# A one-core decoder layer: early rows ahead of the experts' weights, 71 tiles, rebuilt pads, tables and tail

**Profiler page.** The page is one execution under the profiler, slowest core; times in us unless marked ns, Lnnn a source line. Parts: engine busy times, 40 slices in busy tenths (PEclk is TensorE's granted clock), DMA queues, the critical chain, the costliest instruction groups (busy, mean ns, idle before and its releaser), DMA issues.

```text
span 796.7 us, 19065 instructions
## 1 busy us (share of the span) xinstructions
PE 703.1 (88%) x5538; PEld 589.7 (74%) x5539; DVE 535.0 (67%) x1460; ACT 366.1 (46%) x832; POOL 335.3 (42%) x482
## 2 busy tenths in 40 slices
PE   3268989999999999999999997579999999996765
PEld 2156768888888888888887886558888888875654
DVE  2136468877778778877677687767777777763664
ACT  2156485566565665566654552214434444431110
POOL 4231234554455444554424436504444444444340
PEclk9679899999999999999999999979999999996899
DMA  8700001111111111110111245624433333324663
GB/s 298 255 21 10 11 33 48 42 59 33 59 40 46 46 46 46 39 59 19 40 47 41 57 157 179 192 73 144 132 89 100 105 100 95 102 67 147 185 184 118
DMA packets 49139, 70.95 MB, mean 89 GB/s; under 512 B 5797, under 2 KB 32175, under 8 KB 49104
## 3 DMA queue, kind: packets, MB, share of 16 engines
q1 hardware_dynamic: 34848, 44.23, 18.8%
q0 software_dynamic: 6576, 16.95, 5.8%
q10 hardware_dynamic: 7680, 9.32, 3.2%
HBM read 44.09 MB, written 27.43 MB: 90 GB/s over the span
## 4 chain that ended last, share of the span: by engine, by line
PE 71%; DVE 13%; issue 5%; ACT 3%; DMA 3%; SPq 2%; POOL 2%; DVEq 0%; ACTq 0%; POOLq 0%
PE bank L1614 13%; PE bank L1103 11%; PE score_banks L1614 7%; PE bank L1094 6%; PE score_banks L1200 4%; PE score_banks L1087 4%; DVE z L1707 2%; PE bank L1111 2%; PE bank L1121 2%; PE score_banks L1232 2%; PE bank L1622 2%; DMA x_all<-in_x 2%; PE score_banks L1221 2%; PE score_banks L1637 2%; PE bank L1232 2%
## 5 line engine op out<-in xcount | busy, mean ns | idle before, releaser
L1051 POOL DMA_INDIRECT rows_out<-ek,dest_i x72 | 70.6, 980 | 111.1 <-DVE ek L2161 80.1
L908 POOL TENSOR_SCALAR var<-mv 128x2 f32<-128x2 f32 x48 | 9.2, 192 | 172.7 <-DVE mv L1701 172.5
L961 POOL DMA_INDIRECT rows_in<-xs,pos_cur x64 | 70.0, 1093 | 27.4 <-issue 22.1
L1784 DVE TENSOR_REDUCE mx<-score_banks 128x16 f32<-128x1920 f32 x32 | 69.0, 2156 | 10.8 <-PE score_banks L1200 10.8
L801 ACT ACTIVATE th<-bank 128x256 f32<-128x256 f32 x72 | 27.6, 383 | 105.2 <-PE bank L1614 105.2
L598 ACT ACTIVATE p_full<-score_banks 120x1024 f32<-120x1024 f32 x64 | 62.1, 1022 | 20.6 <-PE score_banks L1221 20.6
L2151 DVE SCALAR_TENSOR_TENSOR gate<-th,bank 128x256 f32<-128x256 f32 x72 | 30.3, 421 | 51.4 <-ACT th L801 51.4
L1094 PE MATMUL bank<-w2s_sb,sth 128*128 128x256 f32 x128 | 38.9, 457 | 27.4 <-DVE x_all L1897 21.8
L1614 PE MATMUL bank<-w_hi,xe_hi 128*128 x144 | 58.5, 406 | 1.0 <-DVE xe_lo L2139 1.0
L1103 PE MATMUL bank<-xn_hi,self_hi 128*128 128x256 f32 x180 | 55.5, 309 | 2.5 <-issue 2.5
L1614 PE MATMUL bank<-w_hi,xe_lo 128*128 x144 | 57.7, 401 | 0.0
(11 more groups left out here) (240 smaller groups left out, 2153.9 us busy)
## 6 DMA issues: line engine op xcount, KB each, us to landing
xe<-rows_in SPq DMA_DIRECT2D x72, 128.5 KB
w_raw<-rows_out SPq DMA_DIRECT2D x16, 512.0 KB, 3.7
x_all<-in_x SPq DMA_DIRECT2D x16, 256.0 KB, 2.7
w_sb<-in_w SPq DMA_DIRECT2D x1, 4096.0 KB, 18.8
x3n_rows<-x3n_t ACTq DMA_DIRECT2D x16, 256.0 KB, 2.0
w_raw<-in_w SPq DMA_DIRECT2D x2, 2048.0 KB, 9.1
out<-x_all ACTq DMA_DIRECT2D x16, 256.0 KB, 2.2
w_sb<-in_w SPq DMA_DIRECT2D x1, 2048.0 KB, 23.3
```

Source lines behind the costliest of these rows:

```text
L961: g.indirect_dma_start(out=rows_in[:], out_offset=bass.IndirectOffsetOnAxis(ap=pos_cur[:, j, k:k + 1], axis=0), in_=xs[:, j, k, :], in_off ...
L1051: g.indirect_dma_start(out=rows_out[:], out_offset=bass.IndirectOffsetOnAxis(ap=dest_i[:, s:s + 1], axis=0), in_=ey[:, s, :], in_offset=No ...
L1784: dve.tensor_reduce(mx[:, :, :, 2 * c:2 * c + 2].rearrange("p j r e -> p r j e"), SC[:, :, 0:2 * TT * S].rearrange("p r (j e s) -> p r j e ...
```

**Timings so far.**

| what | before |
|---|---|
| median of 3 runs | 799.39 us |
| profiled execution, its own time | 798.7 us |
| its span | 796.7 us |
| TensorE (PE) busy | 703.1 us (88%) |
| VectorE (DVE) busy | 535.0 us (67%) |
| ScalarE (ACT) busy | 366.1 us (46%) |
| GpSimd (POOL) busy | 335.3 us (42%) |
| chain that ended last, TensorE's share | 71% |
| mean granted TensorE clock | 0.955 |
| DMA | 70.95 MB, mean 89 GB/s |

**Task.**

```python
x = x + self_attn(layernorm(x))        # linear attention, causal, gated keys
x = x + cross_attn(layernorm(x), ctx)  # 16 heads, 120 context rows a batch
x = x + ffn(layernorm(x))

def ffn(xt):                            # xt: 4096 x 256
    scores = softmax(xt @ gate_w.T)
    top_scores, sel = top_k(scores, 2)
    # each of the 8192 (token, expert) rows, scaled by its score:
    h = silu(xe @ w1[e]) * (xe @ w3[e]);  routed = h @ w2[e]
    hs = silu(xt @ w1s) * (xt @ w3s);     out = hs @ w2s
    return out.at[token].add(routed)
```

**Modification.**

- Start: the rows of batches 2 and 3 are asked for before the experts' weights, the weights of w1 and w3 in two halves, with the context of batch 1 between them and w2. The shared expert's weights come after the rows of batch 1. The first weight casts of ScalarE wait for three loads, that is all of the experts' weights.
- Tiles: 71 instead of 72, the most that 8192 rows in 8 regions can need.
- Pads: three blocks of 128 pad rows behind each region's end as it stands after batch 14, all from SyncE's queue behind the load of w2; the scatter of batch 15 waits for them.
- Tables: running sums by one multiplication with a triangle and a reduction, one tile per partition, then two transposes on TensorE and two copies; the table for TensorE's registers is made after the others.
- Drain: the work of the last four turns and of the shared expert of batches 0 to 7 stands in another order on every engine, with two buffers for its low and high parts, and other banks.
- Tail: each fetched result has a buffer of its own (16 of 512 KB, in the freed weight buffers), so the loads wait for nothing; the shared expert alternates between two sets of banks and two buffers, and VectorE does gate and product of the next batch before the sums of the last.
- Some semaphores are merged.

The diff, cut to its core; of the lists of calls in the drain, which only change order, nothing is shown.

```diff
     IDLE_ROW = E * REGION
     ROW = D + 1
+    PAD = TT + 1
     RESULTS = B * T * TOP_K
-    EXPERT_TILES = TOP_K * NT + E
+    EXPERT_TILES = (TOP_K * B * T + E * (P - 1)) // P
+    assert EXPERT_TILES % 2 == 1
...
-        split_x = ((xn_hi, xn_lo), tuple(t[:].rearrange("p a c n -> p (a c n)").rearrange("p (c t) -> p c t", c=KC)
-                                         for t in (xe_hi, xe_lo)))
+        back_hi, back_lo = ((a, b[:].rearrange("p a c n -> p (a c n)").rearrange("p (c t) -> p c t", c=KC))
+                            for a, b in ((xn_hi, eh_hi), (xn_lo, eh_lo)))
+        room = w13_hi[:].rearrange("p e c n -> p e (c n)")
+        split_x = [(xn_hi, xn_lo)] + [tuple(room[:, e, a * KC * T:(a + 1) * KC * T].rearrange("p (c t) -> p c t", c=KC)
+                                            for a in range(2)) for e in range(E)]
+        late_sh = (sth, th)
...
-        GOT = 4
         LATE = B // 2
-        assert B % GOT == 0 and E * KC * D == HEADS * T
-        got = w2_raw[:].rearrange("p e c n -> p (e c n)").rearrange(
-            "p (g j k d) -> p g j k d", g=GOT, j=TT, k=TOP_K)
+        GOT = TT * TOP_K * D
+        assert E * KC * D == HEADS * T == 4 * GOT and E * KC * 2 * D == 8 * GOT and B == 16
+        got = [t[:].rearrange("p e c n -> p (e c n)")[:, n * GOT:(n + 1) * GOT]
+               .rearrange("p (j k d) -> p j k d", j=TT, k=TOP_K)
+               for t, m in ((w2_raw, 4), (w13_raw, 8), (w2_sb, 4)) for n in range(m)]
...
-        def pad_regions(eng, nc_eng, experts):
-
+        def pad_regions(eng, nc_eng):
             eng.wait_ge(padi_s, 1)
-            for e in experts:
-                row = nc_eng.value_load(pad_i[0:1, e:e + 1], min_val=0, max_val=IDLE_ROW)
-                eng.dma_start(rows_in[bass.ds(row, P), :], pad_rows[:]).then_inc(padded, 16)
+            for e in range(E):
+                row = nc_eng.value_load(pad_i[0:1, e:e + 1], min_val=0, max_val=IDLE_ROW - PAD * P)
+                eng.dma_start(rows_in[bass.ds(row, PAD * P), :].rearrange("(a p) d -> p a d", p=P),
+                              pad_rows[:].rearrange("p (a d) -> p a d", a=1).to_broadcast([P, PAD, ROW])).then_inc(padded, 16)
...
-            for dst, src in shared_weights:
-                sp.dma_start(dst[:], src.rearrange("(c p) n -> p c n", p=P)).then_inc(shared_in, 16)
             def load_x(b):
                 sp.wait_ge(x_in, 16 * b)
                 sp.dma_start(x_all[:, bass.ds(b * TT, TT), :], x_v[bass.ds(b, 1)].squeeze(0)).then_inc(x_in, 16)
@@ -404,14 +408,20 @@
                 sp.dma_start(ctx_sb[:], ctx_mem[bass.ds(b, 1)].squeeze(0)).then_inc(ctx_in, 16)
 
             load_x(1)
-
-            sp.dma_start(w13_sb[:], w13.rearrange("e (c p) n -> p e c n", p=P)).then_inc(exp_w_in, 16)
+            for dst, src in shared_weights:
+                sp.dma_start(dst[:], src.rearrange("(c p) n -> p c n", p=P)).then_inc(shared_in, 16)
+            load_x(2)
+            load_x(3)
+            for e in range(0, E, 4):
+                sp.dma_start(w13_sb[:, e:e + 4], w13[e:e + 4].rearrange("e (c p) n -> p e c n", p=P)).then_inc(exp_w_in, 16)
+            load_ctx(1)
             sp.dma_start(w2_sb[:], w2.rearrange("e (c p) n -> p e c n", p=P)).then_inc(exp_w_in, 16)
-            load_x(2)
-            load_ctx(1)
-            with sp.Fori(2, B - 1) as b:
-                load_x(b + 1)
+            load_x(4)
+            load_ctx(2)
+            with sp.Fori(3, B - 2) as b:
+                load_x(b + 2)
                 load_ctx(b)
+            load_ctx(B - 2)
             load_ctx(B - 1)
...
-            pad_regions(sp, nc.sync, range(0, E // 2))
             sp.dma_start(w2_raw[:], w2.rearrange("e (c p) n -> p e c n", p=P)).then_inc(raw_in[3], 16)
+            pad_regions(sp, nc.sync)
 
             sp.wait_ge(scattered, 16 * B * TT * TOP_K)
             sp.wait_ge(padded, 16 * E)
...
-            sp.wait_ge(ey_out[0], 8 * EXPERT_TILES)
-            sp.wait_ge(ey_out[1], 8 * EXPERT_TILES)
-            def load_got(n, b):
-                if n >= GOT:
-                    sp.wait_ge(sum1_s, max(n // 2 - 1, 0))
-                    sp.wait_ge(fin_s, n - GOT + 1)
-                sp.dma_start(got[:, n % GOT], got_v[b]).then_inc(got_in[n % GOT], 16)
-
-            for k in range(LATE):
-                load_got(2 * k, k)
-                load_got(2 * k + 1, B - LATE + k)
+            load_tile(EXPERT_TILES - 1, 0)
+
+            sp.wait_ge(ey_out[0], 8 * (EXPERT_TILES + 1))
+            sp.wait_ge(ey_out[1], 8 * (EXPERT_TILES - 1))
+            for k in range(B // 2):
+                sp.dma_start(got[k], got_v[k]).then_inc(got_in[k], 16)
+                sp.dma_start(got[B // 2 + k], got_v[B // 2 + k]).then_inc(got_in[k], 16)
...
-                    act.wait_ge(exp_w_in, 32)
+                    act.wait_ge(exp_w_in, 48)
...
+            pool.wait_ge(padded, 16 * E)
             scatter(15)
...
+            def turn_tables(bank):
+                pe.wait_ge(tab_step, 11)
+                for k in range(2):
+                    i = pe.transpose(bank[0:1, k * P:(k + 1) * P], tile_er[:, k:k + 1], ident[:])
+                i.then_inc(tab_p, 1)
...
             for k in range(LATE):
                 b = B - LATE + k
-                after(pe, su_s, b)
-                shared_up(b, 0, A, *split_x[k % 2])
+                pe.wait_ge(su_s, b - 1)
+                shared_up(b, 0, (A, C)[k % 2], *split_x[k])
+                pe.wait_ge(sh_s, b - 1)
+                shared_up(b, 1, (BB, DD)[k % 2], *split_x[k])
                 if k >= 1:
-                    after(pe, x4_s, b - 1)
-                    shared_down(b - 1, C)
-                after(pe, sh_s, b)
-                shared_up(b, 1, BB, *split_x[k % 2])
-            pe.wait_ge(x4_s, B - 1)
-            shared_down(B - 1, C)
+                    pe.wait_ge(x4_s, b - 2)
+                    shared_down(b - 1, (EE, FF)[k % 2], late_sh[(k - 1) % 2])
+            pe.wait_ge(x4_s, B - 2)
+            shared_down(B - 1, (EE, FF)[LATE % 2], late_sh[(LATE - 1) % 2])
...
             def pad_rows_at():
+                dve.wait_ge(base_s, B - 1)
+                dve.tensor_copy(pad_i[:], base[0:1, :]).then_inc(padi_s, 1)
+
+            def make_tables():
                 dve.wait_ge(base_s, B)
-                dve.tensor_copy(pad_i[:], base[0:1, :]).then_inc(padi_s, 1)
-
-            def make_tables():
                 dve.tensor_tensor(cnt[:], base[:], ebase[:], ALU.subtract).then_inc(tab_step, 1)
                 dve.wait_ge(tab_step, 1)
 
                 dve.tensor_scalar(tiles_i[:], cnt[:], 1.0 / P, 0.5 - 0.5 / P, ALU.mult, ALU.add).then_inc(tab_step, 1)
                 dve.wait_ge(tab_step, 2)
-                dve.tensor_copy(tiles[:], tiles_i[:])
-                dve.tensor_copy(tile_end[:], tiles_i[:]).then_inc(tab_step, 1)
+                dve.tensor_copy(tiles[:], tiles_i[:]).then_inc(tab_step, 1)
                 dve.wait_ge(tab_step, 3)
-                for e in range(1, E):
-                    dve.tensor_tensor(tile_end[:, e:e + 1], tile_end[:, e:e + 1], tile_end[:, e - 1:e],
-                                      ALU.add).then_inc(tab_step, 1)
-                    dve.wait_ge(tab_step, 3 + e)
-                t0 = 2 + E
+                dve.tensor_tensor(ends[:], tiles[:].rearrange("p (a e) -> p a e", a=1).to_broadcast([P, E, E]),
+                                  up_to[:], ALU.mult).then_inc(tab_step, 1)
                 dve.tensor_scalar(coef[:], tiles[:], -float(P), float(REGION), ALU.mult, ALU.add).then_inc(tab_step, 1)
-                dve.tensor_tensor(past, iota_t[:].rearrange("p (n a) -> p n a", a=1).to_broadcast([1, EXPERT_TILES, E]),
-                                  tile_end[0:1].rearrange("p (a e) -> p a e", a=1).to_broadcast([1, EXPERT_TILES, E]),
-                                  ALU.is_ge).then_inc(tab_step, 1)
-                dve.wait_ge(tab_step, t0 + 2)
-                dve.tensor_tensor(past_c, past,
-                                  coef[0:1].rearrange("p (a e) -> p a e", a=1).to_broadcast([1, EXPERT_TILES, E]),
-                                  ALU.mult)
-                dve.tensor_reduce(tile_e[:], past, AX.X, ALU.add).then_inc(tab_step, 1)
-                dve.wait_ge(tab_step, t0 + 3)
-                dve.tensor_reduce(tile_r[:], past_c, AX.X, ALU.add).then_inc(tab_step, 1)
-                dve.tensor_scalar(tab_e[:], tile_e[:], float(E - 1), None, ALU.min).then_inc(tab_step, 1)
-                dve.wait_ge(tab_step, t0 + 5)
-
-                dve.scalar_tensor_tensor(out=tile_r[:], in0=iota_t[:], scalar=float(P), in1=tile_r[:], op0=ALU.mult,
-                                         op1=ALU.add).then_inc(tab_step, 1)
-                dve.wait_ge(tab_step, t0 + 6)
+                dve.wait_ge(tab_step, 5)
+                dve.tensor_reduce(tile_end[:], ends[:], AX.X, ALU.add).then_inc(tab_step, 1)
+                dve.wait_ge(tab_step, 6)
```

(199 more changed lines are left out.)

491 lines of the change are left out of this document (247 added, 244 removed).

**Effect.** Faster: a run takes 4.9% less time than it did.

The kernel takes 759.62 us (median of 4 runs, 758.54 to 762.22) instead of 799.41 us: a ratio of 0.951 with a 95% interval of 0.948 to 0.954. The profiled execution took 762.22 us, the longest of the four, with a span of 760.4 us.

What follows compares the result with a forecast made beforehand. The prediction took TensorE to bound the kernel's middle, with the change acting at both ends and in the drain. Savings of 12 + 2.6 + 4 + 18 = 37 us gave 763 us, range 750 to 778.

Steps and rivals of the forecast that it cites:

- the tail: End of the kernel: with two sets of banks and buffers and private fetch buffers, VectorE sets the pace; 18 us saved.
- The start: Start of the kernel: VectorE's 14.5 us wait for batch 2's rows goes, weights land later; 12 us saved.
- the drain: Between steady stage and experts: rebuilt tables come some 10 us earlier, against larger pads; 4 us saved.
- The tile: Experts: 72 tiles take about 186 us, so 71 save 2.6 us.
- The forecast's way to a slower kernel: Pads hold the last scatter until 540 us, tail DMA-bound, start waits for weights: near 802 us; slower 0.03.
- The price of the pads: Drain: 3.2 MB of pads behind 2 MB of weights, last scatter waiting, at 173 to 196 GB/s: over 20 us.
- VectorE's term: Tail: VectorE works 6.0 us of an 8.8 us batch and alone would set a pace of 5.5 to 6 us.
- TensorE's term: Tail: TensorE works 5.1 us of an 8.8 us batch, taking turns with VectorE.
- The prediction's 45 us for 12 MB of DMA: Tail: DMA has 12 MB to move, about 45 us, close behind VectorE's pace.

**Why the prediction was right in its sum, and wrong in two of its terms.**

The kernel became 39.8 us faster, 799.4 to 759.6 us, and 763 us was forecast from four savings of 12, 2.6, 4 and 18 us. The main cause is the tail: it lost 27.3 us of the 36.3 us by which the two traces differ. The start lost 10.6 us and the tiles 3.1 us, and the drain grew by 4.7 us. That the sum came so close is in part luck: the drain was forecast 8.7 us too fast and the tail 9.3 us too slow, and the two cancel. Either miss alone would have given about 772 or 754 us, still within the forecast range of 750 to 778.

**The start was right.** Forecast: 14.5 us of VectorE's wait for the rows of batch 2 vanish, about 3 us return as a wait for weights that land later, 12 us stay. The trace has 10.6 us, with a wait of 5.1 us in front of the first weight casts. Putting the loads back in their old order alone took 770.6 us, 11.0 us more, so the long steady stage hands the start's gain on in full.

**The tile was right.** 2.6 us were forecast for one tile of 72, and the experts took 3.1 us less.

**The drain had the wrong sign.** The prediction named both sides, tables some 10 us earlier, and 3.2 MB of pads behind 2 MB of weights with the last scatter waiting for them, priced the second at over 20 us, and then kept a gain of 4 us. The two do not offset each other: the first tile waits for whichever comes last. Before the change tables and scattered rows came almost together: the tables were ready at 518.1 us, and the last scatter was issued at 515.7 us, so earlier tables alone would have brought the first fetch forward by little. After it the tables were ready at 501.9 us, and TensorE was through with its other work at 503.3 us, but GpSimd waited 17.9 us for the pads, until 509.9 us. The last scatter and the first fetch followed in turn, and TensorE stood idle for 16.1 us. With pads of one block, made after the last batch and waited for by no scatter, the kernel took 749.9 us, 9.8 us less. Nothing else in that run was changed, and its drain took 130.9 us in the trace, against 138.2 us before the change and 142.9 us with the rebuilt pads: these cost more than the tables and the new order had gained. The forecast's way to a slower kernel, the last scatter held until 540 us and 802 us in all, was a sum whose terms it did not give; the scatter came at 510 us. The price of the pads was near, 17.9 us for over 20, but its terms were not: DMA moved 357 and 307 GB/s from 480 to 490 and 490 to 500 us, not 173 to 196, and it had 2 MB more to move, since the last part of w1 and w3 was asked for at 477.0 us, right in front of w2. The Trainium skill, page "DMA: Bandwidth & Descriptors", section "Issuing engines are not separate DMA queues", says that transfers of all issuing engines run on the same 16 DMA engines and interleave. The trace agrees: a store of 256 KB from ScalarE's queue at 482.7 us, beside the weights and pads of SyncE's, took 8.2 us to land, against 2.2 us in the drain before.

**The tail was mis-sized, and its mechanism was only a part of the one at work.** Forecast: two sets of banks and buffers, with a buffer for each fetched result, let TensorE and VectorE stop taking turns, and VectorE sets a pace of 5.5 to 6 us a batch. Banks and fetch buffers alone do not do it: with both kept and only VectorE's old order put back the kernel took 786.0 us, and the prediction had not counted on that order. The pace was mis-sized as well. Measured: TensorE sets it, at 4.57 us, up to 737 us; behind that the chain goes over VectorE's products and sums to the end. Eight batches at 0.9 to 1.4 us less each make 7 to 11 us, and the miss was 9 us. VectorE's term was too high since it was read as busy time, 6.0 us a batch, and a part of that was waiting inside an instruction: its second sum of a pair of fetched rows took 1632 ns in the median before and 692 ns after. In the changed kernel VectorE mostly waits for GpSimd's sum and then does its own three, so that they seldom run side by side; where they do, as at 743.68 us, one took 1.64 us again. The Trainium skill, page "SBUF — State Buffer", section "SBUF: two separate sides", says that a VectorE operation with two SBUF inputs and a GpSimd operation that reads SBUF contend for one pair of ports, with an exclusive lock; the longer sums agree. TensorE's term also shrank, from 5.1 us busy in a batch, at a granted clock of 1.00, to 4.57 us. In every second batch of the middle of the old tail its clock was 0.81 (750 to 759 and 767 to 776 us), between its two levels of 1.2 and 2.4 GHz, and a down projection took 2.7 us there, after 3.15 us of standing still; after the change it was 1.00 from 720 to 740 us, with TensorE busy throughout, and the down projection took 1.73 us. The prediction's 45 us for 12 MB of DMA came from none of its rows, but that DMA would be close behind was so: its share was 1.03 and 1.07 from 720 to 740 us, and GpSimd stood 0.65 and 1.80 us for two of the last fetches.

**What made the tail short is not one part of the change.** Putting back one set of banks and one buffer alone took 792.7 us, and putting back VectorE's old order alone took 786.0 us. Either one costs about as much as the whole tail had gained, 33 and 26 us. In the chain of waits each closes the same kind of circle: down or up projection, tanh and cast on ScalarE, low part and sum on GpSimd, sums on VectorE, and from there back to TensorE, either through the residual sum that frees the only down bank or through a product that stands behind a sum. While all its pieces are in it, it goes around in 8.4 us or more, of which in the old order up to 2 us are clock: four of its first five down projections took 3.5 to 3.75 us. For the old order, that this circle costs most of the time was shown by keeping the order and making all high and low parts ahead: 765.2 us, 21 of the 26 us back. For the single set of banks the circle is read from the chain alone; no run took the cast and the low part out of it. The private fetch buffers are a smaller part: with fetches waiting as if there were four, the kernel took 765.7 us, 6 us more.

Left open: the kernel before took 797.8 to 799.4 us in the three sessions, and the changed kernel was timed in one of them only, so differences of other runs to it are good to about 2 us. Whether the size of the pads, their place in the queue or the wait for them costs the most was not parted, nor what the new tables and the new order of the drain give by themselves. And what the drain would take with the small pads if the low parts of w2 were made earlier was not tried.

**What to carry to other kernels.**

Where several things release the same step, a gain on one and a delay on another must not be added: write down the time at which each would be there, and take the latest. When engines work in program order, look for a circle in the chain of waits; it can run through work of another batch that merely stands in front, and a second buffer and a new order may each be worth little until the other is there. A busy time taken from a stretch in which two engines share data paths is not the price of the work once they no longer meet.

**What the runs showed of the hardware.**

- A sum of 128x512 f32 with both inputs in SBUF took 0.69 us on VectorE alone and up to 1.76 us beside GpSimd's sum; GpSimd's own took 1.28 us alone and 1.71 us in the median before.
- DMA moved 307 GB/s in 490 to 500 us at a share of 1.09, and 381 to 401 GB/s from 720 to 740 us, when sixteen fetches of 512 KB were asked for one behind the other without a wait and results were stored beside them; with four buffers and waits between, the tail before had 174 to 211 GB/s (732 to 776 us).
- Eight pad transfers, whose source is one tile read three times, kept SyncE's queue issuing for 18.8 us in the changed kernel and for 8.8 us at a third of their size, so that nothing behind them in the queue could have started sooner; the runs do not show why one of them takes that long.
- The same eight matmuls of a down projection took 1.73 us at a granted clock of 1.00 and 3.53 us at 0.56.
